# A preln sequence layer with routed experts: the last quarter of each slab of the first norm moves from VectorE to GpSimd

**Profiler page.** One profiled execution on the slowest core, in us unless ns is written; L12 is line 12 of the kernel. 1 busy time (PEld: TensorE's weight loads), 2 busy tenths in 40 slices (PEclk: granted clock), 3 DMA queues, 4 the chain that ended last, 5 costly groups with the idle time before them and its releaser, 6 DMA issues.

```text
span 4273.7 us, 59624 instructions; the slowest of 8 cores (4225.7 to 4273.7 us)
## 1 busy us (share of the span) xinstructions
PE 3928.9 (92%) x22992; PEld 2155.4 (50%) x22992; DVE 1418.5 (33%) x2707; ACT 1098.3 (26%) x1380; POOL 529.9 (12%) x591
## 2 busy tenths in 40 slices
PE   6899999989829999999999994699999999999998
PEld 3555555544314444444444442365665656566564
DVE  6555555567600221211212211123223232322323
ACT  4355555551210000000000001132322323232232
POOL 1000000000031111111111110321111111111113
PEclk9999999999959999999999997799999999999999
DMA  7112121156959999999999993598777877777776
GB/s 122 30 31 35 34 37 31 31 109 159 186 110 209 170 161 153 152 152 152 152 154 152 153 153 80 128 214 156 134 135 136 138 133 135 134 134 137 136 134 154
DMA packets 89330, 539.22 MB, mean 126 GB/s; under 512 B 11952, under 2 KB 12336, under 8 KB 35520
## 3 DMA queue, kind: packets, MB, share of 16 engines
q0 software_dynamic: 76368, 489.95, 65.9%
q1 hardware_dynamic: 12688, 45.46, 5.0%
HBM read 937.68 MB, written 44.62 MB: 230 GB/s over the span
## 4 chain that ended last, share of the span: by engine, by line
PE 66%; DMA 4%; issue 1%; POOL 0%; another core or an unknown queue 0%; DVE 0%; ACT 0%; POOLq 0%; DVEq 0%; ACTq 0%; SPq 0%
PE py L1445 22%; PE pg L1424 21%; PE pu L1430 20%; PE pu L1416 3%; DMA xg<-xln_d,idxt 2%; DMA wsl<-wall,idxw 1%; DMA yac<-x_d,idxt 1%; PE pg L1386 1%; POOL wsl L1179 0%; POOL tabu L1146 0%; DVE yac L1370 0%; PE pg L1452 0%; ACT xs L1267 0%; POOL out_s L1200 0%
## 5 line engine op out<-in xcount | busy, mean ns | idle before, releaser
L1424 PE MATMUL pg<-xs,wsl 128*128 128x512 bf16 (+1 forms) x4096 | 826.2, 355 | 23.2 <-issue 12.5
L1430 PE MATMUL pu<-xs,wsl 128*128 128x512 bf16 (+1 forms) x4096 | 817.9, 353 | 0.5 <-issue 0.5
L1445 PE MATMUL py<-wsl,hb 128*128 128x512 bf16 x3584 | 791.5, 382 | 8.0 <-DVE yac L1370 8.0
L1357 DVE TENSOR_TENSOR hb<-tmp,pu 128x384 bf16<-128x384 bf16 (+1 forms) x320 | 185.8, 581 | 1521.0 <-PE pu L1430 1473.9
L1179 POOL DMA_INDIRECT wsl<-wall,idxw x384 | 360.8, 939 | 2499.1 <-PE pu L1430 1482.1
L1370 DVE SCALAR_TENSOR_TENSOR yac<-py,tabu,yac 128x512 f32<-128x512 f32 x544 | 407.7, 750 | 618.3 <-PE py L1445 594.6
L1424 PEld LDWEIGHTS pg<-xs,wsl 128*128 128x128 bf16 x4096 | 402.2, 98 | 400.2 <-issue 37.1
L1298 ACT ACTIVATE tmp<-pg 128x384 bf16<-128x384 f32 (+1 forms) x320 | 163.5, 511 | 1701.8 <-PE pg L1424 1671.6
L1430 PEld LDWEIGHTS pu<-xs,wsl 128*128 128x128 bf16 x4096 | 401.4, 98 | 376.0 <-issue 2.7
L1445 PEld LDWEIGHTS py<-wsl,hb 128*128 128x128 bf16 x3584 | 353.2, 99 | 435.3 <-issue 22.2
L1276 ACT COPY cpw<-wsl 128x4096 bf16 x96 | 346.2, 3606 | 312.6 <-PE py L1445 307.5
(11 more groups left out here) (156 smaller groups left out, 2846.9 us busy)
## 6 DMA issues: line engine op xcount, KB each, us to landing
xt<-x_tm SPq DMA_DIRECT2D x16, 768.0 KB, 14.2
x_d<-xt SPq DMA_DIRECT2D x16, 768.0 KB, 22.8
xb<-x_fm POOLq DMA_DIRECT2D x16, 512.0 KB, 40.4
wq<-wqh POOLq DMA_DIRECT2D x16, 512.0 KB, 5.2
wi<-wip POOLq DMA_DIRECT2D x8, 1024.0 KB, 7.9
wf<-wfh POOLq DMA_DIRECT2D x16, 512.0 KB, 5.3
xln_d<-xlt SPq DMA_DIRECT2D x16, 512.0 KB
xb<-wod POOLq DMA_DIRECT2D x6, 1024.0 KB, 22.1
```

The source lines that it names most:

```text
L1357: v.tensor_tensor(dst, tmp4[n % 2][:, 0:w * 128], up, ALU.mult).then_inc(s_hm, 1)
L1424: mm = t.matmul(pg[n % 2][:, 0:w * 128], wt[:, k * 128:(k + 1) * 128], xv[:, k, ts], start=(k == 0), stop=(k == NK - 1))
L1430: mm = t.matmul(pu[n % 2][:, 0:w * 128], wt[:, H + k * 128:H + (k + 1) * 128], xv[:, k, ts], start=(k == 0), stop=(k == NK - 1))
L1445: mm = t.matmul(py[y % 4][:], hb[:, h0:h0 + 128], wt[:, c * 512:(c + 1) * 512], start=(c == 0), stop=(c == FC - 1))
```

**Starting point.**

| what | before |
|---|---|
| kernel time, median of 3 runs | 4268.43 us (4265.14 to 4843.73) |
| the profiled execution's own time | 4275.19 us |
| span of its slowest core (core 5) | 4273.7 us |
| TensorE matmul busy | 3928.9 us (92%) |
| VectorE busy | 1418.5 us (33%) |
| ScalarE busy | 1098.3 us (26%) |
| GpSimd busy | 529.9 us (12%) |
| TensorE idle before L851 (columns), released by VectorE L602 (normalise) | 13.0 us, 6 times, the longest 3.7 us |
| VectorE passes L600 and L602 of the first norm | 16 each, mean 2292 ns |
| GpSimd between 14.5 and 139.1 us of the span | waits for TensorE |

**Computes.**

```python
x = x + attn(layernorm(x), Wq, Wf, Wi, Wo, g_weight)      # x: (8, 2048, 2048)
x = x + ffn(layernorm(x), gate_w, w_gate, w_up, w_down)   # 2 experts, best one per token

def layernorm(x, eps=1e-5):
    m, v = mean(x, -1), var(x, -1)
    return (x - m) / sqrt(v + eps)                        # this is the part that is touched

def attn(x, ...):                                         # gated linear attention, 16 heads of 128
    q, f, i = x @ Wq, x @ Wf, x @ Wi
    q = silu(q) * 128 ** -0.5;  g = log_sigmoid(f);  k = 1 - exp(g);  v = i
    for t: h = h * exp(g_t) + k_t v_t^T;  o_t = q_t h
    return rms_norm(o) * g_weight @ Wo
```

**Change tried.** In the norm of each slab VectorE normalises quarters 0 to 2, and GpSimd normalises quarter 3 with the same two operations, after the same `s_rr`. GpSimd's scratch is a part of `ob[3]`, a tile that is unused at that time. A new semaphore `s_lnp` tells TensorE that quarter 3 is done, and keeps VectorE from overwriting the mean of slab s-2 before GpSimd has used it. On GpSimd this work stands between the first loads and the load of the second `wi`.

```diff
+        s_lnp = sem("s_lnp")
...
                 load_wf(1)
+                t4 = ob[3][:, 0:4096].bitcast(F32).rearrange("p (k t) -> p k t", k=4)
+                for s in range(NSL):
+                    g.wait_ge(s_rr, s + 1)
+                    x4 = xb[s][:, 3 * 2048:4 * 2048].rearrange("p (k t) -> p k t", k=4)
+                    g.tensor_tensor(t4, x4, mrep[s % 2][:].unsqueeze(1).broadcast_to([128, 4, 512]), ALU.subtract)
+                    g.drain()
+                    g.tensor_tensor(x4, t4, rrep[s % 2][:].unsqueeze(1).broadcast_to([128, 4, 512]),
+                                    ALU.mult).then_inc(s_lnp, 1)
+                    g.drain()
                 load_wi(1)
...
                 def moments(s):
                     v.wait_ge(s_st, 4 * (s + 1))
+                    if s >= 2:
+                        v.wait_ge(s_lnp, s - 1)
...
-                    for q in range(4):
+                    for q in range(3):
                         x4 = xb[s][:, q * 2048:(q + 1) * 2048].rearrange("p (k t) -> p k t", k=4)
...
                         if s + 1 < NSL:
                             moments(s + 1, q)
-                        t.wait_ge(s_ln1, 4 * s + q + 1)
+                        if q < 3:
+                            t.wait_ge(s_ln1, 3 * s + q + 1)
+                        else:
+                            t.wait_ge(s_lnp, s + 1)
                         columns(4 * s, range(4 * q, 4 * q + 4))
```

**Predicted.** The first norm was taken to bound only about the first 140 us of 4,270; slab losses of 7, 4.5, 6.4 and 5.4 us made about 23, less a few absorbed, giving 4289 us, 0.5% slower, range 4262 to 4300.

**Effect.** Change in run time: +1.4%.

The changed kernel takes 4332.21 us in the median of 10 runs, against 4273.91 us for the kernel before in as many; in some executions of every kernel the cores of a die ran at a lower granted clock (up to 4988.29 us), so the ratios and the times of single executions given from here on rest on the others. The ratio is 1.0137, with a 95% interval of 1.0102 to 1.0172: slower by 1.4%, about 58 us. The two profiled executions took 4275.19 us and 4323.44 us, 48.2 us apart, which lies within the interval (1.0102 to 1.0172 are 44 to 73 us).

A forecast was written before the change was run, and what follows sets the result against it.

The forecast's parts named there:

- GpSimd's pass: In each slab's norm, GpSimd's pass over 2,048 elements estimated at one to three VectorE passes, likeliest two, 4.6 us.
- the turns: In each slab's norm, VectorE and GpSimd alternate rather than overlap; third quarter ready 23.4 us after the start.
- slab 0, about 7 us: Norm of slab 0: 9.2 us of GpSimd work minus the 2 us TensorE wait that goes away, about 7 us lost.
- slab 1: Norm of slab 1: third quarter ready at 23.4 us against TensorE's own pace of 18.9, 4.5 us lost.
- slab 2: Norm of slab 2: third quarter ready at 23.4 us against TensorE's own pace of 17.0, 6.4 us lost.
- slab 3: Norm of slab 3, where TensorE waits again: 23.4 + 1.0 us against 19.05, 5.4 us lost.
- The prediction's sum: Losses of the four slabs in the first norm, about 23 us together, less a few absorbed.
- The other side: First norm: engines truly overlap, fourth quarter ready before third; slab 0 gains 2, slab 3 about 3.7 us; 4262 us; no separate chance.
- what is lost in the norm stays lost: From the first norm to the end: savings or losses pass through TensorE, which is busy nearly throughout.

**Why the prediction was wrong in size and right in direction.**

**The main cause: one drain.** The change puts a drain between GpSimd's subtraction and multiplication, and GpSimd had issued the first loads of `x`, `wq`, `wi` and `wf` by 14 us. The drain of slab 0 ended only when the last of these had landed, near 83 us. GpSimd stood idle for 42.58 us, and TensorE waited 30.5 us for the quarter that it then finished. With semaphore waits in place of the drains, all else unchanged, the ratio to the kernel before fell from 1.0137 (1.0102 to 1.0172) to 1.0044 (1.0015 to 1.0072), two intervals that don't overlap. A drain put alone between two tiny sets in the kernel before held GpSimd for 50.75 us. With half of the loads issued behind slab 0's work instead of ahead of it, the hold moved with them: 12.17 us in slab 0 and 26.46 us in slab 1.

**The step that failed.** The prediction was 4289 us, 0.5% slower, with 4262 to 4300 us as its range; the change is 1.4% slower. Its sum had two terms per slab, GpSimd's pass and the turns, and took GpSimd's second pass as ready to follow the first. It had no term for the drain between them, with the loads that GpSimd had under way: 42.58 us of idle time in slab 0, which made the norm 27.0 us longer than the same change without the drains. The diff shows `g.drain()` right behind the loads, and the trace of the kernel before shows transfers still landing at 80 us (`trif`, a small constant issued at 13.2 us, lands after 66.8 us). No row of that trace prices a drain on GpSimd, and VectorE's drains in the norm cost 0.08 us each with the same loads under way, so its price could not be read there; but the step "slab 0, about 7 us" should have asked what that drain waits for. Slab 0 came out 33.9 us longer.

Slab by slab, against the kernel before (slab 0 from VectorE's first normalising pass to the fourth quarter's columns, slabs 1 and 2 from the fourth quarter's columns of the slab ahead to their own, slab 3 from there to its first `wi` columns; slowest core of each profile). "Semaphores" is the change with its GpSimd drains replaced by semaphore waits; "no overlap" is that with GpSimd also waiting until VectorE has done its three quarters; "loads split" is the change with its drains, but with the loads of slabs 2 and 3 and of `wf` issued behind GpSimd's work on slab 0:

| added us | predicted | after | semaphores | no overlap | loads split |
|---|---|---|---|---|---|
| slab 0 | 7 | 33.9 | 5.7 | 3.6 | 3.5 |
| slab 1 | 4.5 | 1.6 | 3.0 | 1.5 | 18.1 |
| slab 2 | 6.4 | 6.5 | 6.8 | 3.6 | 3.0 |
| slab 3 | 5.4 | 4.6 | 4.3 | 3.2 | 4.1 |
| sum | 23 | 46.6 | 19.8 | 11.9 | 28.7 |

For the kernel before these stretches are 53.08 - 34.02, 78.47 - 53.08, 102.17 - 78.47 and 131.42 - 102.17 us; after, 88.45 - 35.47, 115.48 - 88.45, 145.72 - 115.48 and 179.52 - 145.72.

**That the two engines take turns: right, and shown.** The prediction expected turns between VectorE and GpSimd rather than overlap, with VectorE's third quarter late by all of GpSimd's work. Where both work on the norm from its start, as in slab 2 of the changed kernel, two VectorE passes per slab grow from 2.29 us to between 5.97 and 6.00 us, since each waits out a whole GpSimd pass; with GpSimd held back until VectorE is done, all 24 are 2.29 us again. Each turn costs VectorE 3.7 us and not the 4.6 us of the prediction. The Trainium skill, "SBUF — State Buffer", section "Who interferes with whom", states that a VectorE instruction with two SBUF inputs contends with a GpSimd instruction that reads SBUF, and calls the contention an exclusive lock. By that rule each waits for the whole pass of the other, and the trace agrees: VectorE's second pass in slab 2 ended 2.15 us after GpSimd's first, close to its 2.29 us alone.

**GpSimd's price: a little too high.** The estimate was 4.6 us for a pass; alone it takes 4.05 us, 1.77 times VectorE's 2.29 us. The Trainium skill, "GPSIMD Engine Reference", section 3.1, gives 4497 ns for a float32 addition of 2,048 elements. Here, with bfloat16 on one side, 4.05 us were measured, less than that.

**The sum without the drain: near.** The prediction's sum was 23 us. The stretch from VectorE's first normalising pass to TensorE's first `wf` columns (median of the 8 cores) took 104.4 us before and 151.2 us after; with semaphore waits in place of the drains it took 124.2 us, so it grew by 19.8 us. There TensorE waited for VectorE's quarters (24.7 us of idle time) and never for GpSimd's. The prediction had VectorE's third quarter ready 23.4 us after the start; in slab 0 it was ready after 21.5 us, and in the kernel before after 14.2 us. With GpSimd kept out until VectorE is done, the stretch grew by only 11.4 us: VectorE is undisturbed then, and the fourth quarter, with two slower passes, is ready 22.5 us after the start instead of 18.9. Taken as steps from run to run, the 46.8 us of the changed kernel divide into 11.4 us for the slower engine, 8.4 us more for letting the two meet, and 27.0 us more for the drain. The last is a net figure: while GpSimd was held in slabs 0 and 1, it also disturbed VectorE less.

**The other side was not there.** The way to a gain was a fourth quarter ready before the third, beside an undisturbed VectorE. With semaphores in place of the drains the fourth quarter was ready before the third (12.3 us after the start against 21.5 us in slab 0), but VectorE was not undisturbed: it waited out two GpSimd passes, 7.4 us in each slab, where it had been spared 4.75 us.

**That what is lost in the norm stays lost: borne out within the scatter.** The loss is 46.7 us at the first `wf` columns, 47.8 us at the first load of expert weights, and 48.2 us at the end of the profiled execution. That close an agreement is partly luck: the kernel before with drains between tiny sets on GpSimd, which lost nothing in the norm, reached its first load of expert weights 17 us later than the kernel before did. The ratios say the same with more executions behind them: 1.0137 is 44 to 73 us by its interval, around the 46.8 us lost in the norm, and 1.0044 with semaphores is 6 to 31 us, around 19.8 us.

**What to carry to other kernels.**

Before an operation with a drain is put on an engine that also issues loads, look at what that engine has issued and when it lands: with loads under way that took 69 us to land, a drain held GpSimd for 43 to 51 us here. A semaphore that the engine's own operations increment orders them as well, for 0.14 us in these runs. And before work is shared out between VectorE and GpSimd, check whether both read two operands from SBUF. Here both did, and each pass of one engine waited for the whole pass of the other, so that GpSimd's slower passes were added to VectorE's instead of running beside them.

**What the runs showed that was not expected.**

- A drain on GpSimd lasted until the transfers that GpSimd had issued had landed: 42.58 us, 44.36 us, 50.75 us, 12.17 us and 26.46 us in five places, and 0.1 to 0.2 us where none of them was under way. VectorE's drains, with the same transfers under way, took 0.08 us. The profile puts GpSimd's idle time under "issue", with no releaser.
- In the changed kernel and in slab 0 of the one with half the loads moved, the engine was free again 1 to 2 us after the last packet (83 and 84.25 us; 52 and 53.23 us).
- The turns are exact to 0.2 us: a VectorE pass of 2.29 us shows as 5.97 to 6.00 us behind a GpSimd pass of 4.05 us, and a GpSimd pass shows as 5.92 to 6.18 us behind a VectorE pass.
- During TensorE's wait of 30.5 us its granted clock was 0.50 to 0.57 of full, and the next twenty matmuls took 6.12 us. In the kernel before, where the same twenty followed a wait of 2.00 us, they took 6.16 us, so the longer wait made them no slower.
